# The front in another order, and the constants loaded in two pieces

**Trace summary.** How to read it: one execution, slowest core, us unless ns; L and a number is a source line. 1 busy time by engine, 2 the same in 40 slices (tenths; PEclk the granted TensorE clock), 3 DMA queues, 4 the chain that set the end, 5 groups by cost and what they waited for, 6 DMA issues and landing times.

```text
span 96.6 us, 2643 instructions; the slowest of 8 cores (94.5 to 96.6 us)
## 1 busy us (share of the span) xinstructions
PE 89.1 (92%) x1068; PEld 75.5 (78%) x1070; DVE 67.9 (70%) x147; ACT 43.9 (45%) x100; POOL 26.0 (27%) x33
## 2 busy tenths in 40 slices
PE   5999799998989989999699699999999999999970
PEld 3779444496747857996599489899999999999960
DVE  0003996899999999859939596799996534782640
ACT  3306639699999774995056403124202040413000
POOL 2000044040000039970899100205036500102200
PEclk9999999999999999999999999999999999999999
DMA  0799989961000000068212712120000000020003
GB/s 19 230 187 248 301 273 347 369 224 37 3 3 7 0 7 0 0 173 232 91 39 56 189 48 109 28 70 17 7 0 0 0 0 7 0 88 21 0 7 109
DMA packets 6411, 8.57 MB, mean 89 GB/s; under 512 B 672, under 2 KB 4896, under 8 KB 6400
## 3 DMA queue, kind: packets, MB, share of 16 engines
q1 hardware_dynamic: 6112, 8.18, 28.6%
q10 hardware_dynamic: 288, 0.22, 0.9%
HBM read 7.35 MB, written 1.05 MB: 87 GB/s over the span
## 4 chain that ended last, share of the span: by engine, by line
PE 47%; DVE 21%; DMA 15%; ACT 7%; issue 4%; SPq 3%; ACTq 0%; DVEq 0%
PE b_banks L554 12%; PE gate_up_banks L554 10%; DMA consts<-in_consts 8%; PE down_bank L797 6%; PE x_bank L797 6%; PE a_banks L613 4%; DMA kept<-vs 4%; SPq L529 3%; DMA vj<-kept 3%; DVE mx L874 3%; ACT kp L386 2%; DVE pT L883 2%; DVE ss L957 2%; DVE wqkv_lo L372 2%; DVE vx L417 2%
## 5 line engine op out<-in xcount | busy, mean ns | idle before, releaser
L577 PE MATMUL gate_up_banks<-warm_in 128*128 128x256 bf16 x42 | 7.7, 362 | 1.1 <-POOL minus_half L351 1.1
L577 PEld LDWEIGHTS gate_up_banks<-warm_in 128*128 128x128 bf16 x42 | 5.4, 133 | 2.8 <-POOL minus_half L351 1.1
L361 POOL TENSOR_TENSOR gl<-gu,gh 128x512 fp32r<-128x512 f32 x3 | 3.9, 1290 | 10.6 <-DVE gh L388 6.7
L860 ACT ACTIVATE th<-gate_up_banks 128x512 f32<-128x512 f32 x4 | 2.4, 595 | 9.1 <-PE gate_up_banks L777 9.1
L409 DVE RECIPROCAL rrx<-root_x 128x1 f32<-128x1 f32 x4 | 0.6, 157 | 8.0 <-ACT root_x L824 8.0
L860 ACT ACTIVATE th<-b_banks 128x512 f32<-128x512 f32 x4 | 2.4, 598 | 7.3 <-PE b_banks L777 7.3
L335 POOL TENSOR_TENSOR xm<-xm,shiftT 128x256 f32<-128x256 f32 x3 | 1.8, 616 | 13.3 <-DVE xm L950 13.3
L361 DVE TENSOR_TENSOR gl<-gu,gh 128x512 fp32r<-128x512 f32 x5 | 3.5, 690 | 2.7 <-ACT gh L386 1.9
L883 DVE STREAM_TRANSPOSE pT<-z 128x512 f32<-128x512 f32 x8 | 5.3, 689 | 0.0
L388 POOL CAST gh<-gu 128x512 fp32r<-128x512 f32 x2 | 1.2, 612 | 14.2 <-DVE gu L1014 14.2
L554 PE MATMUL gate_up_banks<-uh,win_hi 128*128 128x256 f32 x16 | 4.8, 300 | 0.0
(11 more groups left out here) (251 smaller groups left out, 321.6 us busy)
## 6 DMA issues: line engine op xcount, KB each, us to landing
stage<-in_w_upT SPq DMA_DIRECT2D x2, 512.0 KB, 11.9
stage<-in_w_downT SPq DMA_DIRECT2D x2, 512.0 KB, 5.3
kp<-in_emb_in SPq DMA_DIRECT2D x1, 528.0 KB, 6.2
stage<-in_qka SPq DMA_DIRECT2D x1, 528.0 KB, 9.1
wqk<-in_w_qkv SPq DMA_DIRECT2D x2, 256.0 KB, 8.2
gu<-in_w_inT SPq DMA_DIRECT2D x1, 512.0 KB, 11.9
th<-in_w_inT SPq DMA_DIRECT2D x1, 512.0 KB, 12.2
kept<-vs SPq DMA_DIRECT2D x2, 256.0 KB, 2.8
```

Source lines behind the costliest of these rows:

```text
L361: eng.tensor_tensor(gl[:, c % 2], gu[:, c % 2], raw(gh[:, c % 2]), ALU.subtract).then_inc(f_lo[c % 2], 1)
L577: pe.matmul(GUb[:, 0, 0:256], warm_in[:, 0:P], warm_in[:, :], start=True, stop=True)
L860: act.activation(th[:, c % 2].rearrange("p c n -> p (c n)"), Gb[c % 2], ACT.Tanh, scale=0.5).then_inc(f_tanh, 1)
```

**Starting point.**

| | us |
|---|---|
| median of 3 runs | 98.88 |
| lowest, highest | 98.06, 107.16 |
| profiled execution | 98.67 |
| span of its slowest core (core 4) | 96.6 |
| spans of all cores | 94.5 to 96.6 |
| PE busy | 89.1 (92%) |
| VectorE busy | 67.9 (70%) |
| ScalarE busy | 43.9 (45%) |
| GpSimd busy | 26.0 (27%) |

**Task.**

```python
def _L0_cond_ref(x, emb, W_emb, b_emb, g_norm, W_qkv, g_q, g_k, W_out):
    scale_shift = emb @ W_emb + b_emb
    scale, shift = jnp.split(scale_shift, 2, axis=-1)
    xn = _rms_norm(x, g_norm) * (1.0 + scale) + shift
    qkv = xn @ W_qkv
    ...
    q = _rms_norm(q, g_q)
    k = _rms_norm(k, g_k)
    logits = jnp.einsum('bhqd,bhkd->bhqk', q, k) * d ** (-0.5)
    attn = jax.nn.softmax(logits, axis=-1)
    ...
    return o + o @ W_out

def _L0_ffn_ref(hidden_states, ...):
    x = _rmsnorm(hidden_states, ln1_w)
    attn = _attention(x, Wq, Wk, Wv, Wo)       # causal
    mod = MOD_SCALE * jnp.tanh(attn @ A)
    h = _rmsnorm(residual, ln2_w)
    gate = jax.nn.silu(h @ W_in_base.T + mod * (h @ A) @ B)
    return residual + (gate * (h @ W_up_base.T)) @ W_down.T

x = x + _L0_ffn_ref(_L0_cond_ref(x, cond_2048[:, None, :], ...), ...)
```

**Change tried.** The constants come in two transfers on ScalarE's queue: 52 columns, then the identity. What reads the identity waits for the second. One of the two operations of `cols` moves to `g_col`. `shift_cols` is one operation instead of two. VectorE makes scale and shift columns ahead of `x_norm0`, and PE has its first transpose ahead of two `warm` steps. The semaphore of `root` is replaced by one that is there already.

```diff
--- before.py
+++ after.py
@@ LOADS @@
-LOADS = ["emb", "consts", "w_qk0", "w_qk1", "w_v", "wout", "wo_a", "wv", "qka",
+LOADS = ["emb", "consts", "ident", "w_qk0", "w_qk1", "w_v", "wout", "wo_a", "wv", "qka",
@@ PE_ORDER @@
-    ("warm", 9), ("emb_scale", 0), ("emb_shift", 0), ("warm", 10), ("warm", 11), ("x_turn1", 0), ("x_turn0", 0),
+    ("warm", 9), ("emb_scale", 0), ("emb_shift", 0), ("x_turn1", 0), ("warm", 10), ("warm", 11), ("x_turn0", 0),
@@ ACT_ORDER @@
-    ("load", "x0b"), ("load", "consts"), ("sqrt_table", 0), ("x_root1", 0), ("x_root0", 0), ("x_root0", 1),
+    ("load", "x0b"), ("load", "consts"), ("load", "ident"), ("sqrt_table", 0), ("x_root1", 0), ("x_root0", 0),
...
@@ DVE_ORDER @@
-    ("x_norm1", 0), ("cols", 0), ("x_norm0", 0), ("scale_cols", 0), ("shift_cols", 0), ("x_scale1", 0), ("x_shift1", 0),
+    ("x_norm1", 0), ("cols", 0), ("scale_cols", 0), ("shift_cols", 0), ("x_norm0", 0), ("x_scale1", 0), ("x_shift1", 0),
@@ -261,7 +261,6 @@
         x_loaded = {name: sem(f"{name}_loaded") for name in ("x0a", "x0b", "x1a", "x1b")}
         out_stored = sem("out_stored")
         summed = [[sem(f"{x}_summed{t}") for t in range(TB)] for x in "ab"]
-        root_eps = sem("root_eps")
         m_steps = sem("m_steps")
         loaded = {name: sem(f"{name}_loaded") for name in LOADS}
 
@@ -319,9 +318,9 @@
 
         def root(eng, name, n, dst, src):
 
-            eng.tensor_scalar(src, src, EPS, None, ALU.add).then_inc(root_eps, 1)
+            eng.tensor_scalar(src, src, EPS, None, ALU.add).then_inc(done[name][n], 1)
             eng.wait_ge(zeros, nth(POOL_ORDER, ZEROS, ("half", 0)))
-            eng.wait_ge(root_eps, n + 1)
+            eng.wait_ge(done[name][n], 2 * n + 1)
             eng.tensor_tensor(dst, src, minus_half[:, :], ALU.pow).then_inc(done[name][n], 1)
 
         def sbuf_steps(eng, name, n):
@@ -397,7 +396,7 @@
                 else:
                     eng.wait_ge(loaded[load_of(n)], 16)
                 if n[:3] == "qka":
-                    eng.wait_ge(once["cols"], 1)
+                    eng.wait_ge(once["g_col"], 1)
                 if n == "b0":
                     scaled(eng, b3[:, :], raw_of[n]).then_inc(split[n], 1)
                     return True
@@ -439,7 +438,7 @@
                                      kmask[:, 4 + h:5 + h])
                 ins.then_inc(done[f"a_heads{t}"][n], 1)
             elif name == "r_norm":
-                after(eng, "r_rms", n)
+                after(eng, "r_rms", n, 2)
                 for t in range(TB):
                     ins = scaled(eng, tok[n][:, t, :], Bk[n][:, 0, t * D:(t + 1) * D], rr[n][:, t:t + 1])
                 ins.then_inc(done[name][n], 1)
@@ -490,7 +489,8 @@
                 "x1a": (xv[1, :, 0, :], xa[1][:, 0, :]),
                 "x1b": (xv[1, :, 1, :], xa[1][:, 1, :]),
                 "emb": (emb_in.rearrange("(p k) n -> p k n", k=KT), emb),
-                "consts": (consts_d, consts[:, :]),
+                "consts": (consts_d[:, 0:CONST_COLS["ident"][0]], consts[:, 0:CONST_COLS["ident"][0]]),
+                "ident": (consts_d[:, CONST_COLS["ident"][0]:], const("ident")),
                 "w_qk0": (w_qkv[0:P, 0:2 * D], wqk[:, 0, :]),
                 "w_qk1": (w_qkv[P:2 * P, 0:2 * D], wqk[:, 1, :]),
                 "w_v": (w_qkv[:, 2 * D:3 * D].rearrange("(k p) n -> p k n", p=P), wv1[:, :, :]),
@@ -600,7 +600,7 @@
                     mm.then_inc(once[name], 1)
                 elif name[:6] == "x_turn":
                     t = int(name[-1])
-                    pe.wait_ge(loaded["consts"], 16)
+                    pe.wait_ge(loaded["ident"], 16)
                     after(pe, f"x_norm{t}", n, 2)
                     for k in range(KT):
                         mm = pe.transpose(turned(n, t)[:, k, :], tok[n][:, t, k * P:(k + 1) * P], const("ident"))
@@ -887,15 +887,17 @@
                 if name == "cols":
 
                     dve.wait_ge(loaded["consts"], 16)
-                    dve.tensor_scalar(small[:, 0:2], const("b_emb")[:, 0:KT], 1.0, None, ALU.add)
-                    dve.tensor_scalar(small[:, 3:5], const("ln1"), float(HD) ** -0.5, None, ALU.mult).then_inc(once[name], 1)
+                    dve.tensor_scalar(small[:, 0:2], const("b_emb")[:, 0:KT], 1.0, None, ALU.add).then_inc(once[name], 1)
                 elif name == "masks":
                     dve.wait_ge(loaded["consts"], 16)
+                    dve.wait_ge(loaded["ident"], 16)
                     dve.tensor_copy(identb[:, :], const("ident"))
                     dve.tensor_copy(identr[:, :], const("ident"))
                     dve.tensor_copy(maskb[:, :, :], const("causal").unsqueeze(1).to_broadcast([P, H, S])).then_inc(once[name], 1)
                 elif name == "g_col":
                     dve.wait_ge(loaded["consts"], 16)
+                    dve.wait_ge(loaded["ident"], 16)
+                    dve.tensor_scalar(small[:, 3:5], const("ln1"), float(HD) ** -0.5, None, ALU.mult)
                     dve.scalar_tensor_tensor(out=small[:, 2:3], in0=const("g_q"), scalar=float(HD) ** -0.5,
                                              in1=const("g_k"), op0=ALU.mult, op1=ALU.mult)
                     dve.tensor_reduce(kmask[:, 0:4], const("heads").rearrange("p (a h) -> p h a", h=4), AX_X,
@@ -915,9 +917,8 @@
                 elif name == "shift_cols":
                     dve.wait_ge(once["emb_shift"], 1)
                     dve.wait_ge(loaded["consts"], 16)
-                    for k in range(KT):
-                        ins = dve.tensor_scalar(shiftT[:, k, :], Bb[:, 1, k * B:(k + 1) * B],
-                                                const("b_emb")[:, KT + k:KT + k + 1], None, ALU.add)
+                    ins = dve.tensor_tensor(shiftT[:, :, :], Bb[:, 1, 0:KT * B].rearrange("p (k b) -> p k b", k=KT),
+                                            const("b_emb")[:, KT:2 * KT].unsqueeze(2).to_broadcast([P, KT, B]), ALU.add)
                     ins.then_inc(once[name], 1)
                 elif name == "mblk":
                     dve.wait_ge(once["m_mm"], 1)
@@ -929,7 +930,7 @@
                 elif name == "own":
 
                     dve.wait_ge(loaded["wout"], 16)
-                    dve.wait_ge(loaded["consts"], 16)
+                    dve.wait_ge(loaded["ident"], 16)
                     for k in range(KT):
                         seg = wres[:, k, k * P:(k + 1) * P]
                         ins = dve.tensor_tensor(seg, seg, const("ident"), ALU.add)
```

More of the change, by code:

```diff
@@ L104 @@
 ACT_ORDER = [
[4 rows of a table removed]
-    ("a_exp0", 1), ("weigh", "up0"), ("r_square", 0), ("a_exp1", 1), ("r_norm", 0), ("r_hi", 0), ("weigh", "in1"),
[4 rows of a table removed]
+    ("load", "x0b"), ("load", "consts"), ("load", "ident"), ("sqrt_table", 0), ("x_root1", 0), ("x_root0", 0),
[4 rows of a table added]
+    ("weigh", "in1"), ("weigh", "in0"), ("r_square", 1), ("b_k_out", 0), ("b_q_out", 0), ("b_v_out1", 0), ("b_exp1", 0),
[3 rows of a table added]
 ]
 DVE_ORDER = [
[1 row of a table removed]
[1 row of a table added]
     ("x_scale0", 0), ("g_col", 0), ("x_norm0", 1), ("x_norm1", 1), ("masks", 0), ("x_scale0", 1), ("a_sum1", 0),
```

**Estimate beforehand.** The bound was taken as a chain of waits from the constants' transfer, with PE last from 54 us; 0 to 0.4 us gained at the front, 0.2 to 0.3 us at the end, gave 98.6 us, range 97.6 to 99.6 us.

**Effect.** Slower: a run takes 2.0% more time than it did.

The changed kernel is slower: 100.84 us median (100.4 to 101.3) against 98.79 us, ratio 1.0198, interval 1.0154 to 1.0241. Run again on another occasion it took 99.8 us against 98.6 us, ratio 1.0143 (1.0067 to 1.0218). The forecast was 98.6 us, in a range of 97.6 to 99.6 us. Throughout, ratios go by the executions within 1.5% of the fastest of the same kernel, medians by all, and counts of cores by all but two (105.58 and 105.95 us), in which a whole die ran long at a lower clock.

The account below looks back on a forecast made before the run.

Parts of the forecast that it names:

- the front's shift would mostly reach the end: Whole kernel: the chain of waits, with PE its last bound from 54 us on, passes most of a front shift on.
- VectorE would have its columns earlier: VectorE at the front: saves about 0.2 us, perhaps 0.3 us if the 52 columns land ahead of the old 9.19 us.
- PE's sum from the identity's landing to the first projection: PE at the front: 0.38 + 0.81 + 0.38 + 0.81 us, 2.4 us less some 0.3 us overlap, eating most of VectorE's gain.
- with the identity at the old 9.3 us: PE at the front: the identity lands no later than before, so the first projection starts at 11.5 us, the old start.
- The forecast's strongest other way: ScalarE's queue: the identity's 128 added packets wait turns, land 2 us later, kernel 101 us; slower by over 2%: chance 0.04.
- a core whose constants come early gains about 0.2 us: PE at the front, early core (first use 6.71 us, projection 10.29 us): the transpose moves ahead, gaining about 0.2 us.

**Why the prediction was wrong.**

The main cause of the loss is PE's clock: with the constants in two transfers the identity lands after PE has run out of work, the warming matmuls that used to fill this wait now stand behind it, and on some core of every execution the granted clock falls to 0.50 (1.2 GHz instead of 2.4) for the front. The changed kernel took 1.98% and, run again, 1.43% more than the kernel before; with the warming steps put back ahead of the first transpose it took 0.3% more, and with a second pair of them added it took no more (ratio 0.9994), although PE then had 0.81 us more to do. In each of the eight executions of the changed kernel the slowest core was one with a fallen clock; it was on average 1.8 us longer than the slowest core that kept its clock. Counted over all cores of these executions, the clock fell (to a mean under 0.986) in 17 of 64, whose spans average 97.6 us; the 47 that kept it average 95.4 us, as those of the kernel before do (95.4 us over 267). So the late identity without the fall left no loss that shows, though the cores that kept the clock are also those whose transfers tend to come early. Two late ones in one execution set this apart: the core with the identity at 10.16 us and a full clock has a span of 96.1 us, the one with it at 9.96 us and a fallen clock 97.5 us. In the profile taken first, one core with the identity at 9.60 us and the clock at 0.50 began its first projection at 12.71 us, another with the identity at 9.52 us and the clock at 1.00 at 11.33 us.

Point by point:

- That the front's shift would mostly reach the end was right: 1.38 us between the last two cores named at the first projection were 1.04 us at the last addition.
- That VectorE would have its columns earlier was right: first use at 8.51 us instead of 9.19 us on the slowest core. No gain from it shows, since PE and not VectorE became the bound. With all of the change but the split the kernel took 0.9954 of the time of before, with PE's new order alone 0.9955.
- The step that failed is PE's sum from the identity's landing to the first projection, 0.38 + 0.81 + 0.38 + 0.81 us less some 0.3 us of overlap, which was taken at full clock. It asked how long the warming matmuls last and not what they were there for. At a full clock the stretch took even less than the sum, 1.81 us on a core with the identity at 9.52 us; on the slowest core it took 3.11 us, since at the granted 0.50 its first three parts took 0.69, 1.49 and 0.63 us. The Trainium skill, "TensorE: Matmul & The Clock Gate", Part 1, says that the array's clock is gated by how busy PE has recently been, between 1.2 and 2.4 GHz; the trace agrees, with six warming matmuls in 0.82 us at 1.00 and in 1.49 us at 0.50. The same section of the Trainium skill says that the hardware's watch on this is free-running and does not start with the kernel; that these two cores waited 0.87 and 1.00 us for the identity and the clock of the first alone fell is in keeping with it, but no run isolates it.
- A premise of that sum missed as well: "with the identity at the old 9.3 us". The identity was first used at 9.52 to 10.02 us on the four cores of the profile whose transfers come late; on the four such cores of the kernel before the conditioning matmuls ended at 8.91 to 9.29 us, with the whole constants in use by 8.52 to 9.19 us. By itself this costs little: 9.60 us and the 1.81 us at full clock make 11.41 us, no later than the 11.51 us of before. What it does is leave PE without work. (The forecast's own terms also add up to 11.4 us and not to its 11.5.)
- The forecast's strongest other way, an identity that lands 2 us late and a kernel of 101 us, came near the measured time by luck: on the slowest core the identity landed at 9.55 us where the whole had landed at 9.17 us, 0.4 us later, and the clock, which made the loss, was not in it.
- That a core whose constants come early gains about 0.2 us was right: on the three cores of the profile that do not wait for the identity the first projection starts 1.73 us after the end of the conditioning matmuls, where it started 1.99 us after them on the early cores of the kernel before. These cores do not set the time.
- What the pieces are worth: PE's new order with one transfer was no loss (0.9955 and 0.9954, both intervals reach 1). Two transfers and the rest of the change with the old PE order cost 0.3% (1.000 to 1.0059). Both together cost 1.4 to 2.0%: the loss is in the pair.

Why the second piece comes late is shown in part. Putting the identity first moved the lateness to the 52 columns (first use 9.44 us, VectorE idle 1.13 us), so it belongs to the second place in the queue, not to the piece; the kernel then took 1.4% more than before, in the profile with a slowest core at full clock, so that this loss is in part a plain wait. The second transfer is issued at 1.66 us where the whole was at 1.17 us, which makes 0.5 us of the lateness. From there it took 7.9 us to land on the slowest core, where the whole had taken 8.0 us, but 7.2 us against 6.5 us as a mean of the eight cores; that part is open. The page of the profile has 432 packets on that queue, before it had 288, beside 6112 on the other. The Trainium skill, "DMA: Bandwidth & Descriptors", "Queues, rings and completion order", says that each DMA engine goes round-robin between queues, a packet at a time. By that rule more packets would wait more turns among those of the other queue; no run here tests it.

Open is also what exactly decides which core's clock falls. Waits of 0.55 and 0.87 us came with a fall and one of 1.00 us without, in the same execution; in another, one of 1.03 us came with a fall and one of 1.26 us without. On the cores with 0.87 and 0.55 us the clock was down 0.2 and 0.4 us after PE went idle, so the rest of the wait cannot have decided it. With the identity first one core fell while PE still worked through the matmuls of 16 columns, with no idle gap behind them. And with the warming matmuls put back into the wait the clock still fell on 2 of 80 cores, with the second pair on 4 of 80, against 5 of 272 before. The counts over executions carry the cause, not a single gap.

**What to carry to other kernels.**

Matmuls whose output nobody reads can be holding the clock: before moving them, look at what PE waits for at the place they leave, and when that lands on the slowest core. Splitting a transfer so that one engine starts earlier delays the rest of it, so ask who waits for the second piece. Two edits that are each nearly harmless alone (0.9955 for PE's order, 1.003 for the split with the rest of the change) can lose 1.4 to 2% together, so test them crosswise.

**What the runs showed of the hardware that was not expected.**

With a fall of the granted clock, for about 3 us at the front where a profile shows it, the slowest core was 1.1 to 2.6 us longer than the slowest one at full clock, and since the time is that of the slowest of 8 cores, a fall on 17 of 64 cores counted over eight executions was enough to touch all eight. Adding 0.81 us of matmuls whose output nobody reads to the busiest engine made the changed kernel faster: 0.9994 of the time of before, against 1.0143 to 1.0198. A second transfer of 128 columns, issued 0.5 us behind the first on the same queue, was in use only 1.09 us after the first (8.51 and 9.60 us on the slowest core), in a front whose DMA engines were near fully busy (shares of 0.89 to 1.16 in the half microseconds from 8 to 10 us).
